# A selective scan on one core: all weighings of the states on GpSimd, the normalization on ScalarE a round ahead

## The diff under test

GpSimd weighs the states of all 8 pairs, each ahead of the polynomial steps that stood in front of it, and VectorE and ScalarE lose the even weighings and the copies of C's rows. C's rows get 4 slots instead of 2, the states 3 instead of one for even and two for odd pairs, and `dBx` two pairs of PSUM banks (the banks of the copy are free), so that `enter(m + 1)` waits for scan m-1 instead of scan m. The polynomial's split moves by one step: GpSimd does five steps instead of six, VectorE three instead of two. ScalarE normalizes batch r+3 in round r in two passes, x minus the mean and then times the reciprocal deviation; VectorE keeps batches 0 to 2 and makes the negated means. TensorE turns, convolves and projects the coming batch ahead of the sums of the same step.

```diff
-LOG_DVE = 2
+LOG_DVE = 3
...
 
+    def centre(self, act, b):
+        act.wait_ge(self.dve_stats, (1 if b < 4 else 2) * STATS_LINKS)
+        act.wait_ge(self.xT_done, b)
+        for c in range(TILES):
+            ins = act.activation(self.xn[:, c, :], self.k.x[:, b * TILES + c, :], ACT.Identity, bias=self.k.stats[:, b * TILES + c, 1:2])
+        ins.then_inc(self.centred, 1)
+
+    def spread(self, act, b):
+        act.wait_ge(self.centred, b - 2)
+        for c in range(TILES):
+            ins = act.activation(self.xn[:, c, :], self.xn[:, c, :], ACT.Copy, scale=self.k.rstd[:, b * TILES + c:b * TILES + c + 1])
+        ins.then_inc(self.xn_ready, 1)
+
     def stats(self, dve, batches):
 
         dve.wait_ge(self.k.collected, batches[-1] + 1)
         chain = Chain(dve, self.dve_stats, self.stats_chained)
         finish_stats(dve, chain.link, self.k, batches)
+        part = slice(batches[0] * TILES, (batches[-1] + 1) * TILES)
+        chain.link(dve.tensor_scalar(self.k.stats[:, part, 1], self.k.stats[:, part, 0], -1.0, None, ALU.mult))
...
 
+    def log_steps(self, dve, b, first, last):
+        if first == 0:
+            dve.wait_ge(self.poly_ready, b + 1)
+        link = Chain(dve, self.dve_pre, b * LOG_DVE + first).link
+        for c in LOG1P[LOG_DVE - 1::-1][first:last]:
+            link(dve.scalar_tensor_tensor(self.pl[:, :], self.pl[:, :], c, self.ee[:, :], ALU.add, ALU.mult))
+
     def step_length(self, dve, b):
-        dve.wait_ge(self.poly_ready, b + 1)
-        link = Chain(dve, self.dve_pre, b * LOG_DVE).link
-        for c in LOG1P[LOG_DVE - 1::-1]:
-            link(dve.scalar_tensor_tensor(self.pl[:, :], self.pl[:, :], c, self.ee[:, :], ALU.add, ALU.mult))
         dve.scalar_tensor_tensor(self.dt[:, b % 2, :], self.zb[:, b % 2, :], 0.0, self.pl[:, :], ALU.max, ALU.add).then_inc(self.dt_ready, 1)
         dve.wait_ge(self.dt_ready, b + 1)
         dve.tensor_tensor(self.dtxb[:, :], self.dt[:, b % 2, :], self.hT[:, b % 3, 1:S + 1], ALU.mult).then_inc(self.dtx_ready, 1)
...
         nA, diag, hT, dt, dtxb = k.nA, front.diag, front.hT, front.dt, front.dtxb
-        brow, crow = sb("brow", [P, 2, 2, S]), sb("crow", [P, 2, 2, S])
+        brow, crow = sb("brow", [P, 2, 2, S]), sb("crow", [P, C_RING, 2, S])
         dA = sb("dA", [P, 2, 2, S])
         hs = sb("hs", [P, 2, 2, S])
         ch = sb("ch", [P, 4, 2, S])
         yg = sb("yg", [P, S])
         yb, postb = ps("yb"), front.pre2
-        cb, dBx = ps("cb", 2), ps("dBx", 2)
-        hs_even = k.gate_a0[:, :, :].rearrange("p b d -> p (b d)")
+        dBx = [ps(f"dBx{i}", 2) for i in range(2)]
+        states = [k.gate_a0[:, :, :].rearrange("p b d -> p (b d)"), flat(hs[:, 0, :, :]), flat(hs[:, 1, :, :])]
         zeroed = sem("s_zeroed")
-        b_loaded, c_loaded = [sem(f"b_loaded{s}") for s in range(2)], [sem(f"c_loaded{s}") for s in range(2)]
...
-        c_copied = sem("c_copied")
+        b_loaded, c_loaded = [sem(f"b_loaded{s}") for s in range(2)], [sem(f"c_loaded{s}") for s in range(C_RING)]
+        dA_ready, dBx_ready, scan_done, ch_ready, y_acc, yg_ready, out_done, x_ready = (
+            sem("s_" + n) for n in ("dA_ready", "dBx_ready", "scan_done", "ch_ready", "y_acc", "yg_ready", "out_done", "x_ready"))
         act_passed = front.act_passed
         block = ctx.enter_context(nc.Block())
-        CREDITS = {x_ready: 1, y_acc: 4, ch_ready: 1, pool_ch_ready: 2, dBx_ready: 2, scan_done: 2, c_copied: 1, yg_ready: 1}
+        CREDITS = {x_ready: 1, y_acc: 4, ch_ready: 2, dBx_ready: 2, scan_done: 2, yg_ready: 1}
+
+        def same_states(m):
+
+            return m - HS_RING if m >= HS_RING else max(n for n in range(PAIRS) if n % HS_RING == m) - PAIRS
+
...
                         sp.wait_ge(dBx_ready, r * PAIRS + m - 1 + 2)
                     load(brow, m, 0, b_loaded)
-                    if post or m >= 2:
-                        if m % 2:
-                            sp.wait_ge(pool_ch_ready, r * HALF + m // 2 + 2)
-                        else:
-                            sp.wait_ge(c_copied, r * HALF + m // 2 + 1)
+                    if post or m >= C_RING:
+                        sp.wait_ge(ch_ready, r * PAIRS + m - C_RING + 1 + 2)
...
-                    pool.wait_ge(c_loaded[1], (r * HALF + i + 1) * 16)
-                    pool.wait_ge(scan_done, r * PAIRS + m + 1 + 2)
-                    pool.wait_ge(y_acc, r * PAIRS + m + 1)
-                    pool.tensor_tensor(flat(ch[:, m % 4, :, :]), flat(hs[:, i % 2, :, :]), flat(crow[:, 1, :, :]), ALU.mult).then_inc(pool_ch_ready, 1)
-
-                if back:
-                    front.log_start(pool, r + 1)
-                    poly_first(pool, front, chain)
-                    poly_more(pool, front, chain, LOG_MORE[0])
-                weigh_states(1)
-                if back:
-                    poly_more(pool, front, chain, *LOG_MORE[1:3])
-                weigh_states(3)
-                if back:
-                    poly_more(pool, front, chain, *LOG_MORE[3:5])
-                weigh_states(5)
-                if back:
-                    poly_more(pool, front, chain, *LOG_MORE[5:])
-                    poly_end(pool, front, chain)
-                weigh_states(7)
-                if back and post:
-                    split_weights(r - 1)
+                    q = r * PAIRS + m
+                    pool.wait_ge(c_loaded[m % C_RING], (r * C_USES + m // C_RING + 1) * 16)
+                    pool.wait_ge(scan_done, q + 1 + 2)
+                    pool.wait_ge(y_acc, q + 1)
+                    pool.tensor_tensor(flat(ch[:, m % 4, :, :]), states[m % HS_RING], flat(crow[:, m % C_RING, :, :]), ALU.mult).then_inc(ch_ready, 1)
+
+                for m in range(PAIRS):
+                    weigh_states(m)
+                    if back and m == 0:
+                        front.log_start(pool, r + 1)
+                        poly_first(pool, front, chain)
+                        poly_more(pool, front, chain, LOG_MORE[0])
+                    if back and m == 1:
+                        poly_more(pool, front, chain, LOG_MORE[1])
+                    if back and m == 2:
+                        poly_more(pool, front, chain, LOG_MORE[2])
+                    if back and m == 3:
+                        poly_more(pool, front, chain, *LOG_MORE[3:])
+                        poly_end(pool, front, chain)
+                    if back and post and m == 6:
+                        split_weights(r - 1)
 
             rounds(pool, step)
...
                 def add_pair(r, m):
-                    if m % 2:
-                        pe.wait_ge(pool_ch_ready, r * HALF + m // 2 + 1 + 2)
-                    else:
-                        pe.wait_ge(ch_ready, r * HALF + m // 2 + 1 + 1)
+                    pe.wait_ge(ch_ready, r * PAIRS + m + 1 + 2)
...
                 for m in range(PAIRS):
+                    if ahead and m == 0:
+                        front.turn(pe, b)
+                    if ahead and m == 2:
+                        pe.wait_ge(x_ready, r)
+                        front.conv(pe, b)
+                    if ahead and m == 3:
+                        front.bc_rows(pe, b)
+                    if ahead and m == 5:
+                        front.z(pe, b)
                     if m == Y_LAG:
                         y_start()
                     if m >= Y_LAG:
                         add_pair(r, m - Y_LAG)
                     elif post:
                         add_pair(r - 1, m - Y_LAG + PAIRS)
-                    if ahead and m == 1:
-                        front.turn(pe, b)
-                    if ahead and m == 2:
-                        pe.wait_ge(x_ready, r)
-                        front.conv(pe, b)
-                    if ahead and m == 4:
-                        front.bc_rows(pe, b)
-                    if ahead and m == 5:
-                        front.z(pe, b)
                     if post and m == PAIRS - 2:
                         turn_back()
...
                     act.sem_inc(act_passed, 1)
                     act.activation(dA[:, m % 2, n % 2, 1:S], dt[:, r % 2, 1:S], ACT.Exp, scale=nA[:, n:n + 1]).then_inc(dA_ready, 1)
-                    if m % 2 == 0 and n % 2:
-                        act.wait_ge(c_loaded[0], (r * HALF + m // 2 + 1) * 16)
-                        act.wait_ge(ch_ready, r * HALF + m // 2 + 1)
-                        act.activation(flat(cb[:, :, :]), flat(crow[:, 0, :, :]), ACT.Copy).then_inc(c_copied, 1)
                     if post and n == 5:
                         gate()
...
                         front.copy_bc(act, b)
+                    if r + 3 < B and n == 11:
+                        front.centre(act, r + 3)
+                    if r + 3 < B and n == 13:
+                        front.spread(act, r + 3)
                     if ahead and n == N - 1:
                         front.copy_z(act, b)
 
...
                     dve.wait_ge(front.dtx_ready, r + 1)
```

(82 more changed lines are left out.)

## The program it belongs to

```python
def _L1_attn_ref(x, conv_w, W_bc, b_bc, W_dt, b_dt, W_dtp, b_dtp, A_log, Dcoeff):
    xp = jnp.pad(x, ((0, 0), (1, 1), (0, 0)))
    u = xp[:, :-2] * conv_w[0] + xp[:, 1:-1] * conv_w[1] + xp[:, 2:] * conv_w[2]
    u = jax.nn.silu(u)
    BC = u @ W_bc + b_bc
    Bcoeff, Ccoeff = jnp.split(BC, 2, axis=-1)
    A = -jnp.exp(A_log)
    dt = jax.nn.softplus((u @ W_dt + b_dt) @ W_dtp + b_dtp)
    y = _ssm_chunked_scan(x, A, Bcoeff, Ccoeff, dt)
    # for each state n: s[t] = exp(A[n] dt[t]) s[t-1] + dt[t] x[t] B[t, n],  y[t] = sum over n of C[t, n] s[t]
    return y + x * Dcoeff
...
h = _layernorm(x, axis=-1) * (1 + ca) + sa
x = x + ga * _L1_attn_ref(h, ...)
```

## Where the time went without the edit

| | before |
|---|---|
| median of three runs | 1761.32 us (1758.82 to 1764.29) |
| the profiled execution | 1767.51 us, its span 1765.5 us |
| DVE busy (VectorE) | 1247.3 us, 71% |
| POOL busy (GpSimd) | 891.0 us, 50% |
| ACT busy (ScalarE) | 1064.9 us, 60% |
| PE busy (TensorE matmul) | 1325.0 us, 75% |
| issues of `brow` and of `crow` | 64 each, 512 KB, 5.3 and 5.2 us from issue to landing |

### Profiler output for the unedited kernel

The page is one execution under the profiler, slowest core; times in us unless marked ns, Lnnn a source line. Parts: engine busy times, 40 slices in busy tenths (PEclk is TensorE's granted clock), DMA queues, the critical chain, the costliest instruction groups (busy, mean ns, idle before and its releaser), DMA issues. The chain is left out here.

```text
span 1765.5 us, 29658 instructions
## 1 busy us (share of the span) xinstructions
PE 1325.0 (75%) x8526; PEld 587.4 (33%) x8589; DVE 1247.3 (71%) x2064; ACT 1064.9 (60%) x1633; POOL 891.0 (50%) x849
## 2 busy tenths in 40 slices
PE   4587888888888888764665466766555898988898
PEld 3233333333333333332333222222222344444443
DVE  4667767676767667853787688888994666665654
ACT  2277666666667676653554445555533677776686
POOL 3033525252525252433886355565632666766677
PEclk8599999999999899986787777787887999999999
DMA  4231313131313132100000476665654666765675
GB/s 130 72 114 46 106 34 106 37 108 38 108 40 99 42 89 63 39 2 0 1 0 1 133 225 217 221 221 201 210 202 98 164 171 163 184 168 153 173 191 131
DMA packets 123690, 198.73 MB, mean 113 GB/s; under 512 B 24604, under 2 KB 60088, under 8 KB 123576
## 3 DMA queue, kind: packets, MB, share of 16 engines
q1 hardware_dynamic: 122136, 195.08, 38.3%
q10 hardware_dynamic: 1440, 2.10, 0.4%
HBM read 167.76 MB, written 28.84 MB: 111 GB/s over the span
## 5 line engine op out<-in xcount | busy, mean ns | idle before, releaser
L959 DVE TENSOR_REDUCE bmax<-p1b 128x4 f32<-128x512 f32 x640 | 410.8, 685 | 140.1 <-PE p1b L704 135.4
L642 ACT ACTIVATE pT<-p2b 128x512 f32<-128x512 f32 x640 | 349.1, 602 | 193.4 <-PE p2b L756 192.2
L1918 POOL TENSOR_TENSOR hid_l<-e_hid,hid_h 128x1024 f16<-128x1024 f32 (+1 forms) x136 | 281.1, 2075 | 132.0 <-ACT hid_h L2060 131.4
L2176 DVE TENSOR_TENSOR e_hid<-ub,share 128x1024 f32<-128x1024 f32 x128 | 156.1, 1223 | 150.4 <-ACT ub L2073 129.4
L593 POOL CAST nsp<-qneg 128x16 bf16<-128x16 f32 x64 | 12.6, 197 | 442.9 <-DVE qneg L970 442.9
L1630 PE MATMUL yb<-ch,ident 128*128 128x512 f32 x256 | 156.3, 750 | 66.4 <-POOL ch L1592 52.1
L771 PE MATMUL ob<-pT,vs 128*32 128x512 f32 (+3 forms) x2048 | 194.7, 468 | 1.9 <-POOL pT L602 1.2
L2073 ACT ACTIVATE ub<-ub 128x1024 f32<-128x1024 f32 x128 | 129.2, 1009 | 82.5 <-PE ub L1974 80.7
L756 PE MATMUL p2b<-qs,ks 50*128 50x512 bf16 (+3 forms) x1024 | 131.1, 315 | 56.9 <-ACT pT L642 44.8
L2060 ACT ACTIVATE hid_h<-e_hid 128x1024 f16<-128x1024 f32 (+1 forms) x136 | 139.2, 1024 | 25.2 <-DVE e_hid L2176 25.1
L602 POOL TENSOR_SCALAR_AFFINE_SELECT pT<-pT 128x1280 f32<-128x1280 f32 (+2 forms) x192 | 145.0, 787 | 11.5 <-ACT pT L642 11.5
(11 more groups left out here) (263 smaller groups left out, 2530.6 us busy)
## 6 DMA issues: line engine op xcount, KB each, us to landing
share<-shares SPq DMA_DIRECT2D x256, 256.0 KB, 4.1
brow<-bc_rows SPq DMA_DIRECT2D x64, 512.0 KB, 5.3
crow<-bc_rows SPq DMA_DIRECT2D x64, 512.0 KB, 5.2
q_stacks<-parts SPq DMA_DIRECT2D x96, 128.0 KB
k_stacks<-parts SPq DMA_DIRECT2D x96, 128.0 KB
qs<-q_stacks SPq DMA_DIRECT2D x128, 96.0 KB, 2.3
ks<-k_stacks SPq DMA_DIRECT2D x128, 96.0 KB, 2.3
qs<-nparts SPq DMA_DIRECT2D x128, 4.0 KB
```

Of the source, the lines that this page charges most:

```text
L642: act.activation(pT[:, g2 % 2, stored(w), :], p2b[bank_of(g2, w)][:, :], ACT.Exp, scale=SCALE).then_inc(exp_done, 1)
L959: dve.tensor_reduce(to, bank, AX, ALU.max).then_inc(first_read, 1)
L1918: pool.tensor_tensor(flat(hid_l[:, place(p), 0:n, :]), flat(hid[:, place(p), 0:n, :]), flat(hid_h[:, place(p), 0:n, :]), ALU.subtract).the ...
L2176: dve.tensor_tensor(h, u, flat(share[:, p % SHARES, :, :]), ALU.mult).then_inc(hid_ready, 1)
```

## Measured

New time over old: 1.0068, so slower.

| | before | changed |
|---|---|---|
| median of five runs each | 1763.19 us | 1776.55 us (1773.35 to 1779.07) |
| ratio, 95% interval | | 1.0068 [1.0039, 1.0098] |
| DVE busy | 1247.3 us | 1259.5 us |
| POOL busy | 891.0 us | 956.0 us |
| ACT busy | 1064.9 us | 1046.7 us |

A forecast of 1726 us was made, and the kernel became slower. VectorE lost weighings and normalizations, about 6.8 us of work a round, and is busy for longer than before. Groups by line and shape of the changed kernel, 1037 to 1229 us, answer to the earlier trace rows; the columns are the same.

A forecast was written before the change was run, and what follows sets the result against it. GpSimd was taken to set the pace at 36 to 37 us a round. Seven rounds saving 4.5 us each, the last about 5 and the first polynomial about 1.5 gave 36 to 38, less 2 for DMA: 1726 us, between 1709 and 1742.

The forecast's parts named there:

- VectorE loses 4.8 us of weighings and 2.0 of normalization a round: VectorE's work in a scan round: without these weighings and normalizations it falls from about 38 us to 32 to 33 us.
- a third polynomial step adds about 0.7 us: VectorE's work in a scan round: the polynomial step moved over from GpSimd costs about 0.7 us.
- the chain through the steps, `dt` and two scans: From GpSimd's polynomial to the next round's first scan: adds 1 to 2 us, giving 36 to 37 us a round.
- GpSimd needs 35 us a round: GpSimd's work in a scan round: 8 weighings 18.8, five steps 11.4, start and end 2.1, split 2.85 us.
- the DMA comes close to its limit: Fast half of a round: 8.4 MB of rows a round bring the DMA near its limit; 2 us taken off the saving.
- The strongest way to the slower side: GpSimd keeps half its idle time before weighings, 8 us a round: rounds of 43 us, 1777 us; slower had chance 0.04.

## Looking back

### Why the prediction was wrong

The prediction was 1726 us by a sum of works, and the kernel took 1776.55 us, 0.7% more than the 1763.19 before. The cause is that VectorE and GpSimd block each other. VectorE's polynomial steps and `dt` (the step length made from the polynomial) are operations with two inputs in SBUF, and one that starts while a GpSimd instruction on SBUF runs stands still until that has ended. They took 0.69 us in the kernel before, where GpSimd stood idle beside them, and 2.51 and 2.86 us in the mean of the scan's rounds in the changed kernel, where GpSimd weighs the states or splits the weights of the experts beside them. That is 53.3 us over seven rounds, on the path from the end of GpSimd's polynomial to the first scan of the next round. When the steps were made to read and write PSUM, with GpSimd's order left alone (and one pair of banks for `dBx` and one more copy on ScalarE as the price), they took 0.70 us again and the kernel 1726.41 us, 50 us less.

Step by step:

- That VectorE loses 4.8 us of weighings and 2.0 of normalization a round and comes to 32 to 33 us was right as a count of work: with the steps moved to PSUM, VectorE is busy for 32.21 us of a round of 37.25. In the changed kernel it is 39.3 us in a round of 44.67, and the excess of 7.1 lies in the steps and `dt`.
- That a third polynomial step adds about 0.7 us, and the chain through the steps, `dt` and two scans 1 to 2 us to the pace, is the step that failed. The 0.7 was measured under an idle GpSimd, and the same change that lengthened the chain took that idleness away. From the end of GpSimd's polynomial to the first scan of the next round the changed kernel needs 18.9 us (1112.61 to 1131.54) and the one with the steps in PSUM 11.5 us (1132.13 to 1143.61). The difference of 7.4 us is that of the two rounds, 44.67 and 37.25 us. Without the stretch the 1 to 2 us come out nearly right, as 37.25 is 2.2 above the 35 of GpSimd's work.
- That GpSimd needs 35 us a round, the small gaps between its steps counted, and sets a pace of 36 to 37 was right for its own work, 33.6 us busy in a round, and near the pace that it would allow: 37.25 us was measured once the steps ran free. In the changed kernel it didn't set the pace. It stood idle for 11 us of the 44.67. Of these 8.3 lay ahead of its last two weighings and the first of the next round, whose scans stood behind the stretched steps.
- That the DMA comes close to its limit and takes 2 us was minor, and no run shows such a loss. Over the whole scan VectorE waited for rows of B for 12.0 us in the kernel before, 9.7 in the changed one and 7.3 in that with the steps in PSUM. At the pace of 37.25 us the DMA moved 264 GB/s, at 44.67 us 216 to 220.
- The strongest way to the slower side, half of GpSimd's idle time kept on the path and 1777 us, hit the time by luck and not the mechanism. Idle time of GpSimd was the effect. When two waits were added that make GpSimd stand idle while VectorE does its steps, 27.6 us in all, the kernel became faster, 1743.93 us.

That the kernel with the steps in PSUM came to the 1726 us of the forecast shows that the blocking was the large term left out. That it agrees to the microsecond is luck, as it isn't the kernel that was forecast: it has one pair of banks for `dBx` and a copy more.

The load of GpSimd alone isn't the cause either. In the kernel before, two added GpSimd products beside the steps cost 18 us and stretched the two steps from 1.41 to 4.53 us; the same products beside scans, whose second input lies in PSUM, cost 4 us and stretched nothing.

The Trainium skill, page "SBUF — State Buffer", section "Who interferes with whom", states that a VectorE instruction with two SBUF inputs contends with a GpSimd instruction that reads SBUF. It also states that the contention is an exclusive lock and that the order of issue decides who is blocked. The trace agrees: in one round of the changed kernel, the pair of steps, the third step and `dt` ended 0.54 to 0.56 us after the GpSimd instruction that they met. The section also says that a VectorE instruction with at most one SBUF input, outside certain fast modes, does not contend; here the scans at 2.29 us and the steps that read PSUM at 0.70 us agree.

What stays open is the worth of each other part of the change by itself: ScalarE's normalization, the second pair of banks and TensorE's order were not tried alone. The gain of 2.2% with the steps in PSUM is that of the whole change without the second pair of banks. From scan to scan, where VectorE runs them back to back, two pairs gave 3.50 us and one pair 3.74.

### What to carry to other kernels

Before giving work to GpSimd, list the VectorE instructions that will run beside it and have both tensor inputs in SBUF: price each at the remaining time of the GpSimd instruction that it meets plus its own, and not at its duration in a trace where GpSimd was idle there. If such an instruction is on the path, put one input in PSUM, or let GpSimd wait until it is through: here some 4 us of waits on GpSimd a round made the changed kernel 33 us faster.

### What the runs showed of the hardware

- A 128x512 VectorE operation of 0.69 us took up to 3.22 us when both inputs were in SBUF and GpSimd was in an instruction on SBUF. A profile counts this as busy time of VectorE and not as a wait, so only the duration, beside that of the same instruction elsewhere, shows it.
- It goes both ways. The split of the weights on GpSimd took 2.85 us alone and 3.29 to 3.33 us where a VectorE operation with two SBUF inputs ran at its start; with the two added waits a weighing that began with `dtxb` (a product with two SBUF inputs) took 2.86 us and the others 2.35. Two weighings in a row beside two such steps took 5.08 us together, and 4.65 beside steps that read one input from PSUM.
- A GpSimd product of 128x1024 took 1.90 us with one tensor as both inputs and 2.35 us with two different ones.
